# A graph layer's self product moved from the last stage into the second edge pass, and a last pair of one tile

**Profiler page.** The page is one execution under the profiler, slowest core; times in us unless marked ns, Lnnn a source line. Parts: engine busy times, 40 slices in busy tenths (PEclk is TensorE's granted clock), DMA queues, the critical chain, the costliest instruction groups (busy, mean ns, idle before and its releaser), DMA issues. The chain is left out here.

```text
span 6647.5 us, 108758 instructions
## 1 busy us (share of the span) xinstructions
PE 5326.2 (80%) x22641; PEld 4077.1 (61%) x22641; DVE 3178.6 (48%) x10747; ACT 2697.0 (41%) x7113; POOL 3670.2 (55%) x4218
## 2 busy tenths in 40 slices
PE   4567767665666669758889899989996799999999
PEld 2344444443444458636667677666664688888888
DVE  8722222211111134467777777666664444444443
ACT  4433333322323222114555555555554244444443
POOL 2477777777777723257777777777773211111110
PEclk7688898888887879879999999999997899999999
DMA  6444444455555533275555555555553211111010
GB/s 161 146 125 126 125 124 126 127 135 137 138 138 138 135 90 108 77 242 143 147 147 146 143 146 144 140 138 138 139 139 77 75 31 31 31 31 31 29 31 6
DMA packets 489451, 744.67 MB, mean 112 GB/s; under 512 B 117334, under 2 KB 372046, under 8 KB 488105
## 3 DMA queue, kind: packets, MB, share of 16 engines
q0 software_dynamic: 171232, 467.42, 26.0%
q1 hardware_dynamic: 310570, 266.73, 16.6%
q10 hardware_dynamic: 7200, 6.56, 0.3%
HBM read 593.23 MB, written 147.19 MB: 111 GB/s over the span
## 5 line engine op out<-in xcount | busy, mean ns | idle before, releaser
L1222 PE MATMUL psB<-reg 128*128 128x257 f32 x4896 | 1553.5, 412 | 359.0 <-DMA reg<-t_hs,sidx 294.9
L1031 POOL DMA_INDIRECT reg<-t_xn,sidx x1632 | 1545.3, 947 | 521.1 <-issue 469.6
L1031 POOL DMA_INDIRECT reg<-t_hs,sidx x1632 | 1547.0, 948 | 502.8 <-issue 475.5
L1222 PEld LDWEIGHTS psB<-reg 128*128 128x128 f32 x4896 | 901.2, 200 | 654.0 <-issue 308.3
L1481 PE MATMUL psA<-reg,fold 128*128 128x257 f32 x3264 | 1006.9, 390 | 136.3 <-DVE nb L2539 127.3
L2205 DVE TENSOR_TENSOR reg<-psT,slot_c 128x1024 f32<-128x1024 f32 x204 | 249.7, 1224 | 1579.4 <-PE psB L1222 1579.0
L2539 DVE SCALAR_TENSOR_TENSOR nb<-psA,reg 128x257 f32<-128x257 f32 x1632 | 665.9, 421 | 522.0 <-PE psA L1481 257.9
L1945 ACT COPY reg<-psB 128x257 f32<-128x257 f32 x1630 | 604.0, 371 | 734.7 <-PE psB L1222 708.6
L1222 PE MATMUL psA<-reg 128*128 128x257 f32 x1632 | 567.7, 466 | 384.1 <-DMA reg<-t_hs,sidx 369.1
L981 POOL TENSOR_TENSOR nb<-nb,half 128x1 f32<-128x1 f32 x300 | 162.6, 558 | 1150.6 <-DVE nb L2078 1149.8
L1481 PEld LDWEIGHTS psA<-reg,fold 128*128 128x128 f32 x3264 | 591.9, 190 | 325.8 <-DVE nb L2539 223.2
(11 more groups left out here) (441 smaller groups left out, 6674.6 us busy)
## 6 DMA issues: line engine op xcount, KB each, us to landing
t_sum<-reg SPq DMA_DIRECT2D x408, 128.5 KB
reg<-t_qk SPq DMA_DIRECT2D x1632, 16.1 KB
reg<-t_hs,sidx POOLq DMA_INDIRECT x1632
reg<-t_xn,sidx POOLq DMA_INDIRECT x1632
nb<-in_x SPq DMA_DIRECT2D x100, 128.0 KB, 4.0
nb<-t_xnT SPq DMA_DIRECT2D x100, 128.0 KB
nb<-t_xn2T SPq DMA_DIRECT2D x100, 128.0 KB
t_sum<-zrow SPq DMA_DIRECT2D x5, 1285.0 KB
```

The source lines that it names most:

```text
L1031: nc.gpsimd.indirect_dma_start(out=GR[:, slot, 0:D], out_offset=None, in_=table_[:, :], in_offset=bass.IndirectOffsetOnAxis(ap=sidx[:, h, ...
L1222: return mm(psums[:, 0:D1], SEL[:, s, :], GR[:, ring_slot, :], start=True, stop=True)
```

**Starting point.**

| what | before |
|---|---|
| median of 3 runs | 6661.55 us (6646.11 to 6662.99) |
| profiled execution | 6649.43 us, span 6647.5 us |
| busy TensorE / weight load | 5326.2 us (80%) / 4077.1 us (61%) |
| busy VectorE / ScalarE / GpSimd | 3178.6 (48%) / 2697.0 (41%) / 3670.2 us (55%) |
| 3160 to 4000 us (`keys` half of the pass): GpSimd busy | 624.78 of 840 us |
| 5400 to 6400 us (last stage): TensorE busy | 986.65 of 1000 us |

**Computes.**

```python
# layer 0's feed-forward, on all nodes; the top half of the router's weights is kept
h = gelu(sel @ w1 + b1); y = (h @ w2 + b2) * w_sel
...
# layer 1, graph part (n = 6250, D = 256)
scores = sum(q[dst] * k[src], -1) * scale + edge_weight * we + be
attn = segment_softmax(scores, dst)
out = segment_sum(v[src] * attn, dst)
x = layer_norm(x + out + (x @ ws + bs), g1, b1)
x = layer_norm(x + gelu(x @ w_ff1 + b_ff1) @ w_ff2 + b_ff2, g2, b2)
...
# layer 1, mixing part: linear attention over all nodes, with qkv = rmsnorm(x) @ w_qkv
# layer 1, last: 8 experts, each D -> D -> D -> D with ReLU, weighted by a softmax of x @ Wr
h = relu(bn(x @ W1 + b1)); h = relu(bn(h @ W2 + b2)); y = sum_e(w_e * (h @ Wo + bo))
```

**Modification.** The product with `ws` (plus `bs`) of each tile is made in the `keys` half of the second edge pass, from the turned tile that is there already, and stored in a table `t_self`; the last stage loads that in place of the turned tile. The reload of the turned tile and the one-off steps behind the keys move some steps. Independently, the last pair works on 128 columns in layer 0's feed-forward, layer 1's feed-forward and the experts.

```diff
+        t_self = table("t_self", D)
...
+        turn_self = [flat_nb[:, 5008 + j * D:5008 + (j + 1) * D] for j in range(TRIO)]
...
+        self_st = [sem(f"self_st{j}") for j in range(TRIO)]
...
-                "C1": ["mm_b", "ev_b", "hs_ok", "q_max", "q_exp", "res_ok"],
+                "C1": ["mm_b", "ev_b", "hs_ok", "q_max", "q_exp", "res_ok", "mm_a", "ev_a"],
...
-                    if not end:
-                        need(sp, "C1", "mm_b", t + 1)
-                        sp.nop(nofuse=True)
-                        sp.dma_start(turn_xT[j], t_xn2T[tile_rows(t + TRIO), :]).then_inc(xT_in[j], 16)
...
                 else:
-                    t = u - 2
+                    t, j = u - 2, (j + 2) % TRIO
...
-                    sp.dma_start(t_q[tile_rows(t), :], turn_q[(j + 2) % TRIO]).then_inc(q_st[(j + 2) % TRIO], 16)
+                    sp.dma_start(t_q[tile_rows(t), :], turn_q[j]).then_inc(q_st[j], 16)
+                    need(sp, "C1", "ev_a", t + 1)
+                    sp.nop(nofuse=True)
+                    sp.dma_start(t_self[tile_rows(t), :], turn_self[j]).then_inc(self_st[j], 16)
+                    if not end:
+                        sp.dma_start(turn_xT[j], t_xn2T[tile_rows(t + TRIO), :]).then_inc(xT_in[j], 16)
...
             def keys_end(it, h):
-                keys(it, h, True)
+                keys(it, h, h > 0)
...
             def bring_back(t, j):
...
             def contexts_begin(it, h):
                 if h == 0:
-                    keys(it, h)
+                    keys(it, h, True)
...
+                sp.wait_ge(self_st[j], 16 * (NA if j > 0 else NA - 1))
...
-                    sp.dma_start(nbuf(s, 1024, D), t_xn2T[tile_rows(t), :]).then_inc(ld[s], 16)
+                    sp.dma_start(nbuf(s, 1024, D), t_self[tile_rows(t), :]).then_inc(ld[s], 16)
...
             def store(g):
...
-            def hidden(g):
+            def hidden(g, n=P2):
...
                         for k in range(KD):
-                            last = mm(psB[b // 2][:, (b % 2) * 512 + (m % 2) * P2:(b % 2) * 512 + (m % 2 + 1) * P2],
-                                      s_w1[:, k, m * P:(m + 1) * P], v_T[:, k, :],
+                            at = (b % 2) * 512 + (m % 2) * P2
+                            last = mm(psB[b // 2][:, at:at + n], s_w1[:, k, m * P:(m + 1) * P], v_T[:, k, 0:n],
...
             def body(g, last=False):
-                hidden(g)
-                forward(g, 0)
+                hidden(g, P if last else P2)
+                done = forward(g, 0)
...
-                forward(g, 1).then_inc(sg["mm_b"], 2)
+                    done = forward(g, 1)
+                done.then_inc(sg["mm_b"], 2)
...
             def keys(it, cc):
...
-                if cc % 16 != 3 or isinstance(u, int) and u < 1:
+                if isinstance(u, int) and u < 1:
...
-                pe.wait_ge(xT_in[j], xT_base[j] + 16 * it + (0 if j == 0 else 16))
-                need(pe, "C1", "q_max", u - 1)
-                for k in range(KD):
-                    last = mm(psT[1][:, 0:3 * HID], turn_xT[j][:, k * P:(k + 1) * P], w_qkv[:, k, :],
-                              start=(k == 0), stop=(k == KD - 1))
-                last.then_inc(sg["mm_b"], 1)
+                if cc % 16 == 3:
+                    pe.wait_ge(xT_in[j], xT_base[j] + 16 * it + (0 if j == 0 else 16))
+                    need(pe, "C1", "ev_a", u - 1)
+                    for k in range(KD):
+                        last = mm(psT[1][:, 0:3 * HID], turn_xT[j][:, k * P:(k + 1) * P], w_qkv[:, k, :],
+                                  start=(k == 0), stop=(k == KD - 1))
+                    last.then_inc(sg["mm_b"], 1)
+                if cc % 16 == 11:
+                    need(pe, "C1", "q_max", u)
+                    for k in range(KD):
+                        last = mm(psT[1][:, 0:D], turn_xT[j][:, k * P:(k + 1) * P], w_s[:, k, :],
+                                  start=(k == 0), stop=(k == KD - 1))
+                    last.then_inc(sg["mm_a"], 1)
...
             def keys_end(it, cc):
...
-                if cc == 43:
+                if cc == 47:
...
-                    need(pe, "C1", "q_max", NT)
+                    need(pe, "C1", "ev_a", NT)
...
             def contexts(it, cc, last=False):
...
             def contexts_begin(it, cc):
-                if cc == 1:
+                if cc == 4:
...
-                if cc == 5:
+                if cc == 12:
...
-                if cc == 10:
+                if cc == 15:
...
+            def tiles_of(p):
+                return 1 if isinstance(p, int) and p == NG - 1 else 2
...
             def residual_and_mix(p):
...
-                for s in range(2):
-                    for k in range(KD):
-                        mm(psRM[s][:, 0:D], nbuf(s, 1024 + k * P, P), w_s[:, k, :], start=(k == 0), stop=False)
+                for s in range(tiles_of(p)):
...
-                           start=False, stop=(k == KD - 1))
+                           start=(k == 0), stop=(k == KD - 1))
...
                     for k in range(KD):
-                        last = mm(psB[1][:, m * P2:(m + 1) * P2], w_ff1[:, k, m * P:(m + 1) * P], z_T[:, k, :],
+                        n = P * tiles_of(p)
+                        last = mm(psB[1][:, m * P2:m * P2 + n], w_ff1[:, k, m * P:(m + 1) * P], z_T[:, k, 0:n],
...
-                for s in range(2):
+                for s in range(tiles_of(p)):
...
-            def wide_layer(ps, weights, e, x, done):
+            def wide_layer(g, ps, weights, e, x, done):
+                n = P * tiles_of(g)
...
                     for k in range(KD):
-                        last = mm(ps[:, m * P2:(m + 1) * P2], weights[:, e, k, m * P:(m + 1) * P], x[:, k, :],
+                        last = mm(ps[:, m * P2:m * P2 + n], weights[:, e, k, m * P:(m + 1) * P], x[:, k, 0:n],
...
             def first_layer(g, e):
...
-                wide_layer(ps1, g_w1, e, y_T, l1_ps)
+                wide_layer(g, ps1, g_w1, e, y_T, l1_ps)
...
             def body(g, finish=True, front=True, experts=True):
...
-                        wide_layer(ps2, g_w2, e, h1_T, l2_ps)
+                        wide_layer(g, ps2, g_w2, e, h1_T, l2_ps)
...
-                        for s in range(2):
+                        for s in range(tiles_of(g)):
...
-                            last.then_inc(lo_ps, 1)
+                            last.then_inc(lo_ps, 2 // tiles_of(g))
...
                     for m in (2 * b, 2 * b + 1):
-                        last_ = fn(hid_T[:, m, :],
-                                   psB[b // 2][:, (b % 2) * 512 + (m % 2) * P2:(b % 2) * 512 + (m % 2 + 1) * P2],
-                                   ACT.Gelu_apprx_tanh, bias=col("ffn_b1", m))
+                        at, n = (b % 2) * 512 + (m % 2) * P2, P if last else P2
+                        last_ = fn(hid_T[:, m, 0:n], psB[b // 2][:, at:at + n], ACT.Gelu_apprx_tanh,
+                                   bias=col("ffn_b1", m))
...
             def tops_end(it, cc):
...
-                if cc == 27:
+                if cc == 31:
...
             def rectified(ps, to, i, e, ready, done, g):
...
+                n = P if isinstance(g, int) and g == NG - 1 else P2
...
-                    last = fn(to[:, m, :], ps[:, m * P2:(m + 1) * P2], ACT.Relu,
+                    last = fn(to[:, m, 0:n], ps[:, m * P2:m * P2 + n], ACT.Relu,
...
+                if cc % 16 == 14:
+                    need(v, "C1", "mm_a", t + 1)
+                    wait(v, self_st[j], 16 * (it if j > 0 else it - 1))
+                    tt(turn_self[j], psT[1][:, 0:D], row("bs"), ALU.add).then_inc(sg["ev_a"], 1)
...
             def keys_begin(it, cc):
...
-            def keys_end(it, cc):
-                keys(it, cc)
-                if cc == 46:
-                    v.wait_ge(pe_one, 4)
-                    link(red(small[:, 2:3], psT[1][:, 0:P], AX.X, ALU.max))
-                    link(red(small[:, 5:6], col("mem_k", 0, MEM), AX.X, ALU.max))
-                    signal(tt(small[:, 2:3], small[:, 2:3], small[:, 5:6], ALU.max))
-                    signal(ts(small[:, 3:4], small[:, 2:3], -1.0, None, ALU.mult))
...
             def contexts(it, cc):
...
             def contexts_begin(it, cc):
-                if cc == 3:
+                if cc == 1:
+                    v.wait_ge(pe_one, 4)
+                    link(red(small[:, 2:3], psT[1][:, 0:P], AX.X, ALU.max))
+                    link(red(small[:, 5:6], col("mem_k", 0, MEM), AX.X, ALU.max))
+                    signal(tt(small[:, 2:3], small[:, 2:3], small[:, 5:6], ALU.max))
+                    signal(ts(small[:, 3:4], small[:, 2:3], -1.0, None, ALU.mult))
+                if cc == 6:
...
-                if cc == 8:
+                if cc == 14:
...
-            body(NA - 1, keys_end)
+            body(NA - 1, keys)
...
+            for j in range(TRIO):
+                v.wait_ge(self_st[j], 16 * (NA if j > 0 else NA - 1))
...
```

(2 more changed lines are left out.)

**After the run.** Run time stayed within half a per cent, down by 0.31%.

| what | before | after |
|---|---|---|
| median, runs side by side | 6658.37 us (10 runs) | 6636.81 us (10 runs, 6627.38 to 6645.41) |
| ratio, 95% interval | | 0.9969 [0.9961, 0.9977] |
| profiled execution, span | 6649.43 us, 6647.5 us | 6630.91 us, 6628.7 us |
| busy TensorE / VectorE / GpSimd | 5326.2 / 3178.6 / 3670.2 us | 5312.3 / 3199.6 / 3673.3 us |

A forecast was written before the change was run, and what follows sets the result against it. TensorE was taken to bound the last stage, and TensorE in lockstep with VectorE the second edge pass. The terms -49 -12 -3 -4 +58 summed to -10 us, so 6652 us, range 6622 to 6684 us.

The forecast's parts named there:

- The likeliest outcome by the forecast: Whole kernel: a time within 0.3% of the kernel before, chance 0.47; faster by more 0.34, slower by more 0.19.
- The last stage is bound by TensorE: Last stage: two tiles' products are 8 instructions per pair at 0.257 us, 2.06 us; about 24 pairs save 49 us.
- In the keys half of the second edge pass TensorE with VectorE sets the pace: Second edge pass: TensorE and VectorE in lockstep set the pace by a little; GpSimd has nothing to hide added work under.
- The product costs 1.0 us per tile and half of VectorE's addition shows: Second edge pass: product about 1.0 us plus half of a 0.42 us addition, 1.2 us for 50 tiles, +58 us.
- The last pair's experts give 12 us: Last pair, one tile: output product and wide instructions shrink, ScalarE shows a little; 1.5 us for each of 8 experts.
- The same pair's feed-forward gives 3 us: Last pair's feed-forward, narrowed to one tile: saves 3 us.
- The first layer's token block gives 4 us: End of the first layer's token block: saves about 4 us.
- The strongest way to the other side: Product and whole addition delay the lockstep, 73 us; last pair gives only 8 us: 73 - 49 - 8 = +16, 6678 us.

**Why the prediction had the direction right and half the size.**

A gain of 10 us was forecast, from 6661.55 to 6652 us with a range of 6622 to 6684 us; measured were 6636.81 us, 21.6 us under the kernel before (6658.37 us in the same comparison, ratio 0.9969 [0.9961, 0.9977]). The likeliest outcome by the forecast, 0.47, was a time within 0.3%; 0.31% lies just beyond it, in the class that had 0.34, and the interval reaches over the line between them.

The main cause of the gain is the last pair's empty tile, not the moved product. With the one-tile work alone the kernel took 6618.88 us where the kernel before took 6644.47 (ratio 0.9961), 25.6 us less; with the move alone it took 6651.5 us (ratio 1.0011 [1.0002, 1.0021]), 7 us more. The two add up to -18.6 us, the full change gives -21.6 and, on another chip, -22.5 us. The forecast had the two parts the same way round, +9 us for the move (58 - 49) and -19 us for the one tile, so its direction is no luck.

- **The last stage is bound by TensorE, so products taken out of it are saved in full: right; the size, 49 us, was off.** The 24 pairs fell by 39.7 us and the stage's start by 4.5 us. The step that failed is 0.257 us for an instruction. The row gave 18.5 us busy for 72, but these come in fours, and the last of each four stands in the row with its whole 0.379 us although the next group starts 0.216 us after it: three times 0.216 and 0.379 are 1.027 us, a quarter of that is 0.257. The spacing in the experts' long runs is 0.216 us (3.45 us for 16), eight of them are 1.73 us a pair, and 23 pairs are 39.7 us, what the stretch shows; the other two pairs' products lie in the stage's start. The Trainium skill, page "TensorE: Matmul & The Clock Gate", section "Step-by-step: what each phase is for", says that one matmul's drain overlaps the next one's fill. By that rule the tail counts once for a run, and this trace agrees (0.379 us long, 0.216 us apart).

- **In the keys half of the second edge pass TensorE with VectorE sets the pace and GpSimd has nothing to hide the work under: right.** It was forecast from VectorE's 132 us of waits for TensorE and hardly any for gathers, although GpSimd looked 97% full. With the change's product left out the half took 1009.1 us, with it 1048.6 to 1060.2 us, and with it GpSimd's waits for index copies grew from 26.5 to 80.9 us in 840 us. The same product added to the contexts half, where VectorE waited 187 us for gathers, left that half at 1021.9 us (1022.9 without). The margin is narrow: before the change the keys half had 660 gathers in 840 us and the contexts half 672. If 672 is GpSimd's own pace, work taken out of the keys half would have gained about 18 us at most, an estimate (12 of 672 gathers in 1008.3 us).

- **The product costs 1.0 us per tile and half of VectorE's addition shows, 58 us in all: too much, by the product's price.** The half grew by 51.9 us in the first pair of traces, by 43.0 us between the traces with the move alone and with the one-tile work alone. The price was again 0.257 us for an instruction; four at 0.216 us are 0.866 us, 42 us for the 49 tiles of this half, and with the move alone TensorE was busy in it for 955.7 us where it had been for 912.9. In the first trace of the full change it was busy for 966.8 us with the same instructions, at a granted clock of 0.98 against 0.99: these 11 us account for the difference between 52 and 43 us, and the forecast has no term for them. The half of the addition, 0.2 us a tile, was not refuted. With the addition cut from 256 columns to one, from 0.419 to 0.154 us, the half took 1050.8 us, with TensorE busy as long as in the traces of 1059.5 and 1060.2 us that have the whole addition: about 9 of 13 us showed. Where the product was left out and the addition kept, the half took 1009.1 us against 1005.6 and 1008.3 us with neither, so the addition by itself nearly vanishes. These are single traces, and the medians (6620.64 us with the addition cut, 6624 us estimated for the change on that chip) can't tell 3 us from 9; how much of the addition shows beside the product stays open.

- **The last pair's experts give 12 us: too little by a third.** They gave 18.7 us, with the move or without it. The wide instructions of 128 columns were taken at the 0.15 us spacing of transposes, yet 16 take 1.81 us, 0.113 us each, half of 256 columns. Beside that, 1.5 us per expert was cut from a computed 1.9 us for ScalarE's layers, which cost two or three tenths only (2.95 us less 1.81 and four times 0.216). An expert fell from 5.18 to 2.95 us.

- **The same pair's feed-forward gives 3 us: it gave none,** because the code doesn't narrow it. It is issued inside the hardware loop, where the pair's number is a register and the test for the last pair is false. All its instructions are still 256 columns wide, and the 24 pairs took 1372.2 us with the one-tile work alone, 1372.1 before.

- **The first layer's token block gives 4 us: it gave 7,** its 16 output instructions (3.5 us) and the narrowed hidden layer (3 us), both on the path. The forecast's 4 us is little more than the first.

Term by term: -44 instead of -49, -18.7 for -12, 0 for -3, -7 for -4, and +43 to +52 for +58. Five terms missed by 3 to 15 us, two one way (5 and 3 us) and three the other (7, 3 and 6 to 15 us). That the sum is off by no more than 12 us is in part luck: with a forecast that is the difference of large terms, these misses could as well have added up. The strongest way to the other side had 73 us in the keys half; it grew by 40 to 55 us in all traces.

**What to carry to other kernels.**

When the bound changes in the middle of a pass, place moved work by who waits for whom there, not by who is busiest: here an engine at 97% that still waited for others hid nothing, and the same four instructions were free in the half where the consumer waits for gathers. Price a matmul that joins or leaves a full queue at the spacing within a long run, not at a row's busy time over its count when the row is made of short groups. And test both halves of a change alone: here one gave 25.6 us and the other took 7 back; and look in the lines by shape whether a special case for the last iteration really left the loop. When two traces of a stretch are compared to price a small term, set TensorE's busy time and the granted clock beside them: 11 us of clock hid 9 us of addition here. And see what a cut-down instruction still costs: one column took 0.154 us where 256 took 0.419.

**What the runs showed of the hardware that was not expected.**

Fp32 matmul instructions of 128 columns with a fresh weight load each ran 0.113 us apart (16 in 1.81 us) in the last pair, although the weight loads' records are 0.19 us long each; the transposes of the edge pass with the same 128 columns stood 0.15 us apart by the row's busy time (97.8 us for 652), but they come in fours of 0.60 us: less one whole 0.273 us that leaves three spacings of 0.109 us. So the 0.15 was the same tail counted again. The Trainium skill, page "Perfetto Trace Analysis", section "Identifying the Most-Contended Engine", says that the matmul busy share is no good measure of how close a kernel is to roofline, because the instructions are pipelined. Here it was a row's busy time over its count that misled: 0.257 and 0.15 us where the spacings are 0.216 and 0.11 us.

The granted clock (1.00 is full speed) in the keys half was slightly lower where the product ran. Over four stretches of 225 us from 3100 us on, it was 0.98, 1.00, 0.99, 1.00 before and 0.99, 0.98, 0.95, 0.99 in the change's first trace. The other traces with the product had 0.99 in all four (the move alone), 0.98 in all four (the addition cut), 0.96, 0.98, 0.99, 0.98 (the product made once more) and 0.98, 0.98, 0.99, 0.99 (the change again); the two others without it 0.99 or 1.00 throughout. TensorE's busy time for the same 4509 instructions followed it, from 955.7 us at 0.99 to 966.8 us at 0.98, and the half's length followed that. Whether the product brings the lower clock or executions differ by themselves isn't shown.
